# A Mamba-2 block with a gated feed-forward: dt projected in column tiles, mixes from one token difference, and a new order of four queues

**Profile.** The page is one execution under the profiler, slowest core; times in us unless marked ns, Lnnn a source line. Parts: engine busy times, 40 slices in busy tenths (PEclk is TensorE's granted clock), DMA queues, the critical chain, the costliest instruction groups (busy, mean ns, idle before and its releaser), DMA issues.

```text
span 372.9 us, 11855 instructions
## 1 busy us (share of the span) xinstructions
PE 320.8 (86%) x4356; PEld 241.9 (65%) x4356; DVE 314.0 (84%) x817; ACT 301.6 (81%) x689; POOL 201.3 (54%) x286
## 2 busy tenths in 40 slices
PE   1989699897989899898989989898989979798673
PEld 1655577666676677767666667767766757667452
DVE  3665679799989979798998989798898979799894
ACT  2689788898989888888989898988989898878310
POOL 5354563836555583745556493745548384354601
PEclk9998879899999989899999999898999999999989
DMA  7561000001010000101010000101010000000001
GB/s 214 147 170 58 2 0 4 1 3 30 3 30 3 30 2 3 31 3 30 3 30 3 29 2 4 31 2 31 2 32 0 4 28 4 28 3 30 4 28 58
DMA packets 17815, 10.40 MB, mean 28 GB/s; under 512 B 736, under 2 KB 17504, under 8 KB 17760
## 3 DMA queue, kind: packets, MB, share of 16 engines
q1 hardware_dynamic: 17760, 9.66, 8.9%
HBM read 5.46 MB, written 4.19 MB: 26 GB/s over the span
## 4 chain that ended last, share of the span: by engine, by line
PE 58%; ACT 19%; issue 11%; POOL 5%; DVE 4%; DMA 1%; SPq 0%; ACTq 0%; POOLq 0%; DVEq 0%
PE front L264 9%; PE y_ps L295 8%; PE front L334 6%; ACT L1015 4%; POOL gated_xn L1422 4%; PE front L278 4%; ACT xn L887 4%; PE bcast L261 4%; PE misc L322 4%; PE front L357 4%; PE front L498 3%; PE front L271 3%; PE misc L458 3%; PE front L311 2%; ACT r_tanh L1029 2%
## 5 line engine op out<-in xcount | busy, mean ns | idle before, releaser
L1534 DVE TENSOR_TENSOR_SCAN bcast<-bcast,starts 128x384 f32<-128x384 f32 x128 | 122.2, 957 | 23.4 <-PE bcast L261 23.3
L1542 DVE TENSOR_TENSOR masks<-bcast,g_all 128x384 f32<-128x384 f32 x128 | 68.6, 546 | 0.6
L1407 POOL TENSOR_TENSOR dtx<-xs,dt 128x256 f32<-128x256 f32 x32 | 19.1, 618 | 74.3 <-DVE dt L1561 69.9
L261 PE MATMUL bcast<-decay_rows,sel 128*128 128x384 bf16 x128 | 41.8, 343 | 4.4 <-DVE masks L1542 4.0
L1338 POOL TENSOR_TENSOR xc<-x_all,mean 128x512 f32<-128x512 f32 x16 | 16.6, 1040 | 50.9 <-ACT xn L887 41.5
L334 PE MATMUL front<-u_t,w_in 128*128 128x256 f32 x128 | 41.0, 454 | 0.0
L295 PEld LDWEIGHTS y_ps<-masks,dtx 64*32 64x32 f32 x2048 | 28.5, 106 | 12.7 <-issue 12.3
L264 PE MATMUL front<-u_t,w_in 128*128 128x512 f32 x64 | 35.9, 650 | 0.0
L295 PE MATMUL y_ps<-masks,dtx 64*32 64x128 f32 (+1 forms) x2048 | 33.9, 248 | 1.3 <-DVE masks L1542 1.0
L344 PE MATMUL misc<-wraw,yz 128*128 128x128 f32 x256 | 34.5, 279 | 0.0
L344 PEld LDWEIGHTS misc<-wraw,yz 128*128 128x128 f32 x256 | 33.3, 196 | 0.6
(11 more groups left out here) (139 smaller groups left out, 872.2 us busy)
## 6 DMA issues: line engine op xcount, KB each, us to landing
x_all<-x SPq DMA_DIRECT2D x16, 256.0 KB, 2.8
out<-x_all SPq DMA_DIRECT2D x16, 256.0 KB, 2.2
wraw<-weights SPq DMA_DIRECT2D x1, 644.0 KB, 4.5
sel<-selectors SPq DMA_DIRECT2D x1, 320.0 KB, 5.1
triangles<-bf_consts SPq DMA_DIRECT2D x1, 128.0 KB, 4.6
rowc<-rows SPq DMA_DIRECT2D x1, 76.0 KB, 4.9
eye<-identity SPq DMA_DIRECT2D x1, 64.0 KB, 4.4
colc<-cols SPq DMA_DIRECT2D x1, 6.5 KB, 2.4
```

The lines of the kernel that those rows point to most:

```text
L261: mm(bcast[h % 2][:, 0:WIDE], sel_head[:, h, :], decay_rows[p][:, :], start=True, stop=True).then_inc(bcast_ps, 1)
L1534: v.tensor_tensor_scan(bcast[h % 2][:, 0:WIDE], bcast[h % 2][:, 0:WIDE], starts[:, :, :].rearrange("p q i -> p (q i)"), 0.0, ALU.mult, ALU ...
L1542: v.tensor_tensor(masks[:, h, :].rearrange("p (q i) -> p q i", q=SEQS), bcast[h % 2][:, 0:WIDE].rearrange("p (q i) -> p q i", q=SEQS), g_a ...
```

**Starting point.**

| what | value |
|---|---|
| time, median of 3 runs | 372.55 us (370.87 to 372.94) |
| the profiled execution: its own time, its span | 374.65 us, 372.9 us |
| busy over the span: PE, DVE, ACT, POOL | 320.8, 314.0, 301.6, 201.3 us |
| share of the chain that ended last: PE, ACT, issue, POOL, DVE | 58%, 19%, 11%, 5%, 4% |
| start of the chain: transfer of `rowc`, the last constant of its wait | 2.74 us, for 4.95 us (to 7.69) |
| 360 to 373 us: busy PE, DVE, ACT, POOL | 5.31, 7.62, 0.35, 1.26 us |
| granted PE clock over the span | 0.957 |

**Reference program.**

```python
xn = layernorm(x)
# attention branch: Mamba-2 on a second layer norm of xn
u = layernorm(xn) * gamma + beta
z, xs, B, C, dt = split(u @ W_in + b_in)
dt = softplus(dt + dt_bias)                        # 8 heads
h_t = exp(dt * A) * h_{t-1} + (dt * xs) x B        # state 64, head 32
y = C . h + D_skip * xs
s = xn + (y * silu(z)) @ W_out + b_out
# feed-forward branch, mixing each token with the one before it
xr = mu_r * xn + (1 - mu_r) * xn_prev
xk = mu_k * xn + (1 - mu_k) * xn_prev
g = silu(sigmoid(xr @ W_r.T) * (relu(xk @ W_k.T) ** 2 @ W_v.T))
out = x + s * g
```

**Patch.** The dt columns of the weights are padded from 8 to 32, so that four tiles of tokens go to four column strips of PE; ACT adds the bias while it evacuates the strips, and a transpose brings the tokens back to the partitions. The skip term takes two ACT operations a group in place of four. The mixes take one difference of neighbouring tokens, made by POOL, and the previous token itself; ACT makes no scaled copies. POOL adds the residual (`final`) in place of DVE. In the prologue PE runs 20 matmuls ahead of its first wait, the constants are split over two waits, and ACT centers the first group. The last group's output is made in two halves. The two hand-written warming calls of ACT in each step are gone, and the order of all four queues is another one.

```diff
-            def project_dt(p, part):
-                if part == 0:
-                    dt_bias()
-                for t in range(2 * part, 2 * part + 2):
-                    last = mm(front[0][:, 32 + t * HEADS:32 + (t + 1) * HEADS], u_t[p][:, t * P:(t + 1) * P],
-                              w_in[:, W_XD + INNER:W_XD + XD], start=False, stop=True, skip_group_check=True)
...
+            def project_dt(p):
+                for t in range(TILES):
+                    last = mm(front[0][t * LINES:(t + 1) * LINES, 0:P], w_in[:, W_XD + INNER:W_XD + XD], u_t[p][:, t * P:(t + 1) * P],
+                              start=True, stop=True)
+                last.then_inc(dt_lines_ps, 1)
+            def transpose_dt(g):
+                pe.wait_ge(dt_lines_ready, g + 1)
+                nc.tensor.transpose(front[0][:, P:2 * P], dt_lines[:, :], eye[:, :]).then_inc(dt_ps, 1)
...
+            def dt_from_lines(g):
+                act.wait_ge(dt_lines_ps, g + 1)
+                fn(dt_lines[:, :], front[0][:, 0:P], ACT.Identity, bias=bias_col[:, 8:9]).then_inc(dt_lines_ready, 1)
...
-            def shares(g, dst, mu, ready, used):
-                after(act, used, g)
-                fn(dst[:, :, :], xn_t[:, :, 1:SEQ + 1], ACT.Copy, scale=colc[:, mu:mu + 1]).then_inc(ready, 1)
...
-                for r in range(2):
-                    last = fn(y_ps[r][:, c * 2 * P:(c + 1) * 2 * P].rearrange("p (q a j) -> p q a j", q=SEQS, a=2),
-                              xs_t[p][:, c, :].rearrange("p (q a r j) -> p q a r j", q=SEQS, a=2, r=2)[:, :, :, r, :],
-                              ACT.Copy, scale=colc[:, C_DSK + c:C_DSK + c + 1])
-                last.then_inc(skip_done, 1)
+                fn(y_all[:, :, c * 2 * P:(c + 1) * 2 * P].rearrange("p r (b j) -> p r b j", j=C),
+                   xs_t[p][:, c, :].rearrange("p (b r j) -> p r b j", r=2, j=C),
+                   ACT.Copy, scale=colc[:, C_DSK + c:C_DSK + c + 1]).then_inc(skip_done, 1)
...
+            def difference(g):
+                pool.wait_ge(xnt_ready, g + 1)
+                after(pool, xk_ready, g)
+                after(pool, xr_ready, g)
+                tt(diff[:, :, :], xn_t[:, :, 1:SEQ + 1], xn_t[:, :, 0:SEQ], ALU.subtract).then_inc(diff_ready, 1)
+            def do_final(s, p):
+                go = s - 2
+                pool.wait_ge(gated_out_ready, go + 1)
+                pool.wait_ge(residual_ready, go + 1)
+                x_o = x_all[:, bass.ds(go * TILES, TILES), :]
+                tt(x_o, gated_out[:, :].rearrange("p (t d) -> p t d", d=D), x_o, ALU.add).then_inc(final_ready, 1)
...
-                v.scalar_tensor_tensor(out=dst[:, :, :], in0=xn_t[:, :, 0:SEQ], scalar=mu_rest[:, n:n + 1], in1=part[:, :, :],
+                v.scalar_tensor_tensor(out=dst[:, :, :], in0=diff[:, :, :], scalar=colc[:, mu:mu + 1], in1=xn_t[:, :, 0:SEQ],
                                        op0=ALU.mult, op1=ALU.add).then_inc(done, 1)
...
-            pe.wait_ge(consts_in, 64)
+            pe.wait_ge(setup_pool, 1)
+            for n in range(20):
+                mm(bcast[n % 2][:, :], share_b[:, :], share_b[:, :].unsqueeze(1).to_broadcast([BIAS_ROWS, TILES, P]), start=True, stop=True)
+            pe.wait_ge(consts_in, 48)
```

More of the change, by code:

```diff
@@ L20 @@
 TOK = TILES * P
[L21 removed]
+LINES = 32
+XD = INNER + LINES
 EPS = 1e-5
@@ L191, in build @@
         out_ps = sem("out_ps")
+        yz_last_ready, y_last_ready, out_last_ps, gated_last_ready = (sem(n) for n in ("yz_last_ready", "y_last_ready", "out_last_ps", "gated_last_ready"))
         yz_second_ready = sem("yz_second_ready")
@@ L232, in _ @@
                     sp.dma_start(x_all[:, at, :], x_tiles[:, at, :]).then_inc(x_in[i], 16)
-            with sp.Fori(0, GROUPS, 1) as g:
+            with sp.Fori(0, GROUPS - 1, 1) as g:
                 sp.wait_ge(final_ready, g + 1)
@@ L236, in _ @@
                 sp.dma_start(out_tiles[:, at, :], x_all[:, at, :]).then_inc(stored, 16)
-            sp.wait_ge(stored, 16 * GROUPS)
+            for q in range(2):
+                at = (GROUPS - 1) * TILES + 2 * q
+                sp.wait_ge(final_ready, GROUPS + q)
+                sp.dma_start(out_tiles[:, at:at + 2, :], x_all[:, at:at + 2, :]).then_inc(stored, 16)
+            sp.wait_ge(stored, 16 * (GROUPS + 1))
         @block.tensor
@@ L251, in _ @@
                     mm(misc[q * STATE:(q + 1) * STATE, 2 + n:3 + n], wraw[:, at:at + STATE], beta, start=True, stop=True)
-            pe.wait_ge(setup_dve, 1)
-            mm(misc[:, P:P + HEADS], gated_xn[:, 0, :], wraw[:, W_XD + INNER:W_XD + XD], start=True, stop=True).then_inc(setup_pe, 1)
+            for m in range(TILES):
+                last = mm(misc[m * LINES:(m + 1) * LINES, 6:7], wraw[:, W_XD + INNER:W_XD + XD], beta, start=True, stop=True)
+            last.then_inc(setup_pe, 1)
             def spread(b, p, h):
@@ L294, in apply_masks @@
                             rows = slice(r * C, (r + 1) * C)
-                            last = mm(y_ps[r][lane:lane + 32, to:to + n], dtx[p][rows, 2 * q + a, h * HEAD_DIM:(h + 1) * HEAD_DIM],
+                            last = mm(y_all[lane:lane + 32, r, to:to + n], dtx[p][rows, 2 * q + a, h * HEAD_DIM:(h + 1) * HEAD_DIM],
                                       masks[rows, h, at:at + n], start=False, stop=True, skip_group_check=True)
@@ L347, in output, with last_output @@
                     last.then_inc(out_ps, 1)
+            def last_output(q):
+                to = (misc, front[0])[q]
+                mm(to[:, 0:2 * P], share_b[:, :], row_parts[:, :].unsqueeze(1).to_broadcast([BIAS_ROWS, 2, D]),
+                   start=True, stop=True, skip_group_check=True)
+                pe.wait_ge(yz_last_ready, q + 1)
+                for r in range(2):
+                    for c in range(HALVES):
+                        at = W_O + c * D
+                        last = mm(to[:, r * P:(r + 1) * P], yz[:, c, (2 * q + r) * P:(2 * q + r + 1) * P], wraw[:, at:at + D],
+                                  start=False, stop=True, skip_group_check=True)
+                last.then_inc(out_last_ps, 1)
             def output_bias():
-                mm(misc[:, :], share_b[:, :], row_parts[:, HEADS:HEADS + D].unsqueeze(1).to_broadcast([BIAS_ROWS, TILES, D]),
+                mm(misc[:, :], share_b[:, :], row_parts[:, :].unsqueeze(1).to_broadcast([BIAS_ROWS, TILES, D]),
                    start=True, stop=True, skip_group_check=True)
@@ L398, in transpose_rows, with do_v0, do_v1, do_xs0 @@
                 last.then_inc(rows_done, 1)
+            def do_v0(s, p):
+                n, f, b, o = stages(s)
+                g, gb = s, s - 1
+                if b:
+                    pe.wait_ge(off_ready, gb + 1)
+                else:
+                    pe.wait_ge(dt_chain, 10)
+                pe.wait_ge(k_act_ready, g + 1)
+                for t in range(2):
+                    mm(misc[:, t * P:(t + 1) * P], k_act[:, t * P:(t + 1) * P], w_v[:, :], start=True, stop=True)
+            def do_v1(s, p):
+                for t in range(2, TILES):
+                    last = mm(misc[:, t * P:(t + 1) * P], k_act[:, t * P:(t + 1) * P], w_v[:, :], start=True, stop=True)
+                last.then_inc(v_ps, 1)
+            def do_xs0(s, p):
+                g = s
+                pe.wait_ge(ut_ready, g + 1)
+                after(pe, z_done, g * 2 - 1)
+                project_xs(p, 0)
+            def do_xs1(s, p):
+                g = s
+                pe.wait_ge(xnt_ready, g + 1)
+                after(pe, z_done, g * 2)
+                project_xs(p, 1)
             def do_rows(s, p):
@@ L408, in do_rows, with do_mB0, do_mB1, do_first @@
                 transpose_rows()
-            def do_xs0(s, p):
-                g = s
-                pe.wait_ge(ut_ready, g + 1)
-                after(pe, z_done, g * 2 - 1)
-                project_xs(p, 0)
-            def do_off1(s, p):
-                pb = 1 - p
-                carry(pb, 1)
-            def do_xs1(s, p):
-                g = s
-                pe.wait_ge(xnt_ready, g + 1)
-                after(pe, z_done, g * 2)
-                project_xs(p, 1)
[L426 to L432, removed]
+            def do_mB0(s, p):
+                g, pb = s, 1 - p
+                pe.wait_ge(setup_dve, 1)
+                pe.wait_ge(masks_ready, g * 2)
+                apply_masks(pb, 1, 0)
+            def do_mB1(s, p):
+                pb = 1 - p
+                apply_masks(pb, 1, 1)
+            def do_first(s, p):
+                project_dt(0)
+                transpose_dt(0)
+                pe.wait_ge(late_in, 64)
+                for c in range(HALVES):
+                    mm(y_all[:, c, :], sel[:, 0:P], sel[:, 0:TOK], start=True, stop=True)
+            def do_bc(s, p):
+                g = s
+                pe.wait_ge(xst_ready, g * 2 + 2)
+                project_bc(p)
             def do_b0(s, p):
@@ L437, in do_b0, with do_b1 @@
                 spread(gb, pb, 0)
```

(323 more changed lines are left out.)

1299 lines of the change are left out of this document (529 added, 770 removed).

**Forecast.** No engine was full; PE, DVE and ACT took turns waiting for each other, so the period should fall with their work. From 372.5 us, 15 for the groups and 4 at the ends left 353.5, say 354 us, range 343 to 366.

**Outcome.** The edit saved 7.6% of the run time.

The changed kernel takes 344.07 us (343.49 to 344.73, median of 4 runs) beside 372.75 us for the kernel before on the same chip: a ratio of 0.9239, 95% interval 0.9199 to 0.9278. The profiled execution took 344.5 us, its span is 342.7 us.

The account below looks back on a forecast made before the run.

Parts of the forecast that it names:

- 15 us for the groups: Steady stretch: the period falls from 21.05 to about 20 us a group, 15 x 1.0 = 15 us saved.
- 4 at the two ends: First matmul no longer waits for the last constants' transfer; last group finished in two halves without POOL: 4 us saved.
- Keeping most of their idle time the period goes to about 20 us: Steady stretch: PE and DVE work comes to some 18.5 us a group; with most idle time kept, about 20 us.
- the new order as an uncertainty: Order of all four queues: called the uncertain part of the forecast, with no time of its own.
- DVE was to lose 0.68 us: DVE, each group: the residual add leaves, 0.68 us less; its two mixes keep their size.
- ACT was to lose about 2 us: ACT, each group: loses scaled copies (1.44 us), warming calls, about 0.5 us of skip calls; gains an evacuation, perhaps 0.35.
- TensorE (PE) was put at 0.5 us less: PE, each group: loses eight dt matmuls (1.0 us) and a bias matmul, gains column-tiled matmuls and a transpose; net 0.5 less.
- POOL's load was forecast at 14.7 us: POOL, each group: gains token difference and residual add, 1.27 us each, to 14.7 us, still the least loaded.
- The way to slower: POOL's waits for dt (4.6 us) and xn (3.1) stay, period 22.4 us, total 389 us; chance of slower 0.10.

**Why the prediction was right about the direction and 10 us short.**

The forecast was 354 us, from a period falling from 21.05 to about 20 us a group, 15 us for the groups and 4 at the two ends. The time is 344.07 us against 372.75 before, at the lower edge of the stated range of 343 to 366.

The main cause is the new order of the four queues. With it almost all the time that VectorE (DVE) spent waiting is gone, about 2 us a group: 11.0 us for decay broadcasts of TensorE and 7.9 us for the dt exponential of ScalarE (ACT) in 200 us before, 0.2 us in all after. DVE is busy 99.5% of the steady stretch and its queue is the period, 19.13 us in most groups and 19.19 in the mean. With the queues in the order of before, and all the new operations, prologue and last group kept, the kernel took 363.7 us beside 373.9 for the kernel before, two thirds of the gain lost. In that run DVE was idle 0.75 us a group and busy 19.7: against the changed kernel about half of the 1.3 us a group was waiting, and half was DVE operations held beside GpSimd (POOL). TensorE's granted clock was 1.00 from 91 to 300 us in both, so it does not explain the difference. With the new order, and the residual add, the scaled copies and the four skip operations put back together, it took 342.5 us, with DVE again busy 99.5% of the stretch. The column-tiled dt was in both of these runs, so the new order was not tried without it.

Point by point:

- "Keeping most of their idle time the period goes to about 20 us" is the step that failed. DVE kept a twentieth of its idle time, not most of it. The period fell to 19.19 us, and 13 periods gave 25.6 us where the forecast had 15 for all groups: that is the whole miss. The forecast took the new order as an uncertainty where it was the main term.
- DVE was to lose 0.68 us with the residual add. Its busy time a group is 19.0 us as before. The add did leave, but POOL, now busy 14.7 us of 19.1, holds DVE's small operations: the polynomial steps went from 203 to 287 ns, eight a group, 0.67 us. With the add alone put back the kernel took 346.3 us, 2.2 more and not the 8.8 that 0.68 us a group would make.
- ACT was to lose about 2 us and lost 1.7: 18.8 to 17.1 us a group. It was worth nothing: with the two scaled copies back on ACT and no token difference on POOL the kernel took 336.5 us. That gain is one held polynomial step, 0.82 us in the changed kernel and 0.19 there; the token difference as such is not shown to cost time, for with it on POOL and that step moved the kernel took 335.5 us.
- TensorE (PE) was put at 0.5 us less and came to 1.0 us less (19.1 to 18.1), at a granted clock of 1.00 where it had been 0.97 (of the 2.4 GHz level). What the column-tiled dt alone is worth was not tried.
- POOL's load was forecast at 14.7 us and is 14.7, though the token difference took 1.03 us and not the 1.27 put for it. The way to slower, its waits staying while its work grew to 22.4 us a group, did not come: the wait for dt left, and the wait that stayed, 3.5 us a group, is a wait for DVE.
- The ends were put at 4 us. Group 0 reaches the carry scaling 5.9 us sooner, and the stretch from there in group 13 to the end is 1.3 us longer: 4.6 us. The reasons given gave little of it, so this agreement is luck. The first matmul on the constants starts at 7.53 us, where it was 7.73: 0.2 us. With the old order and the new prologue group 0 was only 1.6 us sooner, so most of the 5.9 us came with the new order, and its end was 0.2 us shorter than before; what the two halves of the last group are worth alone was not tried. Behind the 20 extra matmuls the first four 128x512 projection matmuls took 1.95 us in place of 3.75; what those 20 alone are worth was not tried.

The hold is shown by one move. A 128x32 polynomial step stood in front of the carry scaling and was recorded at 0.82 us while POOL ran a product; moved four large operations later, with nothing else touched, it left DVE's stream 0.54 us a group shorter and the kernel at 335.5 us. The Trainium skill, "SBUF — State Buffer", section "Who interferes with whom", says that a DVE instruction with two inputs in SBUF contends with a GpSimd instruction that reads SBUF, and one with a single such input, outside the two-port modes, does not. The traces agree: these steps read two tensors from SBUF and in the changed kernel took 0.181 us in the mean with POOL idle and 0.579 with POOL at work, while the scans, whose data lie in PSUM with one input in SBUF, took 957 ns in the mean before and 954 after. They also show that not every meeting costs the full hold: with the scaled copies back, the same step at the same place beside the same product took 0.19 us: it ended 0.05 us after the first of the product's two multiplications, where the held one sat through the second too, and why was not settled.

**What to carry to other kernels.**

When the fullest engine still waits a tenth of its time for others, the order of the queues is a term of the sum of its own: count its busy time as what a better order alone can reach, and look in that busy time for held operations, which a move can still win back. Before moving work to GpSimd, look at which DVE operations read two SBUF tensors at that time, for a 0.6 us operation taken off DVE came back for the most part as held small ones. And once one engine is busy all the time, trust that over the chain of waits: the chain ran along POOL for 53%, yet moving one small DVE operation, with POOL's work unchanged, brought 8.6 us.

**What the runs showed of the hardware.**

A DVE operation of 0.18 us with two inputs in SBUF can be held until a GpSimd operation beside it ends: 0.82 us beside a decay product, 0.861 us in the mean beside a residual add. From 91 to 300 us of all eight traces, the 208 records of such 128x32 operations of over 0.23 us each end 0.045 to 0.112 us after a GpSimd instruction does. Another 20 such records, casts and `TENSOR_SCALAR` operations with one input in SBUF, took 0.26 to 0.50 us and end 0.034 to 0.040 us after one, so one input alone does not always spare an operation; no trace shows their mode. In the records this is busy time of DVE, not a wait, so that it shows neither in the idle column nor among the waits; the mean duration of a small operation that has risen is the sign of it.
